# Adding each expert tile's weighted result onto the output in DRAM with an indirect DMA, in place of a last stage that combines stored results

## The edit

`results_dram`, its read-back and the third stage are gone. Each slot's row now carries, besides its numbers and its token, both chosen experts and both weights (261 floats in place of 258). For each tile VectorE picks the weight that belongs to the tile's expert and multiplies it in when it evicts the result; the indirect DMA from GpSimd then adds the 128 rows onto the token's rows of the output in DRAM (`compute_op=ALU.add`), and leaves out rows beyond the last token. A token's two results are in different tiles, so each add waits until the one before it has landed (`added`), and `ys` is written anew when the add of two tiles before has landed. The sum that lay in `acc` for all batches is now kept in DRAM, in the output: each batch loads `x` into `xin` for the first layernorm, again into `x1` for the residual (the addition of the bias on GpSimd comes later, in the next batch's first window), and stores `x1` to the output after the shared expert was added. The last of those stores is issued behind the loads of the first two tiles, and the first add waits for it.

```diff
 GROUPS = BATCH
-W = D + 2
...
 
...
 
-        acc = sb("acc", [P, TOK_TILES, D])
+        xin = sb("xin", [P, TT, D])
...
         chosen = sb("chosen", [P, 2, TT, E])
...
         pad_i = sb("pad_i", [P, E], I32)
-        second = sb("second", [P, TILES])
+        picked = sb("picked", [P, 2])
...
         ys = [sb(f"ys{i}", [P, D]) for i in range(2)]
-        wide = sb("wide", [P, 4, TT * W])
-        pad_rows = wide[:].rearrange("p a (t d) -> p (a t) d", d=W)
-        got = [[wide[:, 2 * i + c, 0:TT * D].rearrange("p (t d) -> p t d", d=D) for c in range(2)] for i in range(2)]
...
-        xs_in, ys_out = [sem(f"xs_in{i}") for i in range(2)], [sem(f"ys_out{i}") for i in range(2)]
+        xs_in, added = [sem(f"xs_in{i}") for i in range(2)], sem("added")
...
-            sp.dma_start(acc[:, 0:TT, :], x_v[0]).then_inc(x_first, 16)
+            def load_x(b):
+                need(sp, xn_ok, b * TT)
+                sp.dma_start(xin[:], x_v[b]).then_inc(x_in, 16)
+
+            def load_residual(b):
+                need(sp, y_dma, 16 * b)
+                sp.dma_start(x1[:], x_v[b]).then_inc(res_in, 16)
+
+            def store_x1(b):
+                sp.wait_ge(acc_ok, 2 * b + 2)
+                sp.dma_start(out_v[b], x1[:]).then_inc(y_dma, 16)
+
+            load_x(0)
             load_ctx(0)
...
-            for b in range(1, BATCH):
-                sp.dma_start(acc[:, b * TT:b * TT + TT, :], x_v[b]).then_inc(x_rest, 16)
...
-            def element(b, last):
+            def element(b, first, last):
                 for w in range(PAIRS):
+                    if w == 0 and not first:
+                        load_residual(b - 1)
+                    if w == 0 and not last:
+                        load_x(b + 1)
+                    if w == PAIRS - 1 and not first:
+                        store_x1(b - 1)
                     if w == 1 and not last:
                         load_ctx(b + 1)
                     if w == 2 and not last:
...
+            load_residual(BATCH - 1)
...
                 need(sp, c_xt, j - 1)
-                need(sp, c_home, j - 1)
+                need(sp, w_pick, j - 1)
                 row = sp.value_load(tile_r_i[0:1, bass.ds(j, 1)], min_val=0, max_val=SPARE + (E - 1) * P)
                 sp.dma_start(xs[i][:], slots_dram[bass.ds(row, P), :]).then_inc(xs_in[i], 16)
...
             for j in range(4):
                 load_tile(j, j % 2)
+                if j == 1:
+                    store_x1(GROUPS - 1)
...
-            for i in range(2):
-                sp.wait_ge(ys_out[i], 16 * TILES // 2)
-            for g in range(GROUPS):
-                if g >= 2:
-                    sp.wait_ge(d_ok, TT * (g - 1))
-                    sp.dma_start(out_v[g - 2], acc[:, (g - 2) * TT:(g - 1) * TT, :]).then_inc(y_dma, 16)
-                sp.dma_start(got[g % 2][0], results_v[0, g]).then_inc(got_in[g % 2][0], 16)
-            for g in range(GROUPS - 2, GROUPS):
-                sp.wait_ge(d_ok, TT * (g + 1))
-                sp.dma_start(out_v[g], acc[:, g * TT:(g + 1) * TT, :]).then_inc(y_dma, 16)
             sp.wait_ge(y_dma, 16 * GROUPS)
+            sp.wait_ge(added, 16 * TILES)
...
             def residual(b):
                 pool.wait_ge(tgbo_ok, 2)
-                pool.wait_ge(xn_ok, b * TT + TT)
-                mine = acc[:, bass.ds(b * TT, TT), :]
-                nc.gpsimd.tensor_tensor(mine, mine, tgbo[:, :].unsqueeze(1).broadcast_to([P, TT, D]), ALU.add
+                pool.wait_ge(res_in, 16 * b + 16)
+                nc.gpsimd.tensor_tensor(x1[:], x1[:], tgbo[:, :].unsqueeze(1).broadcast_to([P, TT, D]), ALU.add
                                         ).then_inc(xres_ok, 1)
...
-                        if w == 0 and t == T_OUT[1] + 2:
-                            residual(b)
+                        if w == 0 and t == T_RES and not first:
+                            residual(b - 1)
...
             norm_pair(BATCH - 1, PAIRS - 1)
+            residual(BATCH - 1)
 
             pool.wait_ge(out_full, 2 * BATCH)
...
                     pool.wait_ge(c_mark, j)
+                    pool.wait_ge(added, 16 * j)
                 nc.gpsimd.tensor_tensor(mark[:, 1:2], minus_half[:, 0:1], minus_half[:, 0:1], ALU.add).then_inc(c_mark, 1)
                 nc.gpsimd.indirect_dma_start(
-                    results_dram, bass.IndirectOffsetOnAxis(ap=home_i[i][:], axis=0), ys[i][:], None
-                    ).then_inc(ys_out[i], 16)
-
+                    out_rows, bass.IndirectOffsetOnAxis(ap=home_i[i][:], axis=0), ys[i][:], None,
+                    bounds_check=TOKENS - 1, oob_is_err=False, compute_op=ALU.add).then_inc(added, 16)
+
+            pool.wait_ge(y_dma, 16 * GROUPS)
             for j in range(2):
                 scatter_tile(j, j)
             with pool.Fori(2, TILES - 1, 2) as j:
...
 
-            for i in range(2):
-                act.wait_ge(ys_out[i], 16 * TILES // 2)
-            for g in range(GROUPS):
-                if g >= 2:
-                    act.wait_ge(d_ok, TT * (g - 1))
-                act.dma_start(got[g % 2][1], results_v[1, g]).then_inc(got_in[g % 2][1], 16)
-
-
         @block.vector
...
             def layernorm1_stats(b):
-                layernorm_stats(b, tile_rows(b), var_half, stat, ln_stat, ln_var, ln_rstd)
+                dve.wait_ge(x_in, 16 * b + 16)
+                layernorm_stats(b, lambda t: xin[:, t, :], var_half, stat, ln_stat, ln_var, ln_rstd)
...
                 dve.wait_ge(xres_ok, b + 1)
-                mine = acc[:, bass.ds(b * TT + 2 * j, 2), :].rearrange("p t d -> p (t d)")
+                mine = x1[:, 2 * j:2 * j + 2, :].rearrange("p t d -> p (t d)")
...
                                             ).then_inc(g_step, 1)
-                    nc.vector.tensor_scalar(wts[:, :, bass.ds(g * TT, TT)], wn[:].rearrange(by_choice), tg[:, 1:2], None,
-                                            ALU.mult).then_inc(g_step, 1)
+                    nc.vector.tensor_scalar(rows[:, :, D + 3:W], wn[:], tg[:, 1:2], None, ALU.mult).then_inc(g_step, 1)
                 elif part == 11:
                     dve.wait_ge(g_step, k + 15)
                     nc.vector.tensor_tensor(comb[:, :, 0:E], pick[:, 0, :, :], pick[:, 1, :, :], ALU.add
...
-                    nc.vector.tensor_copy(rows[:, :, D + 1:W], topf[:, :, 0:1]).then_inc(g_step, 1)
+                    nc.vector.tensor_copy(rows[:, :, D + 1:D + 3], topf[:, :, 0:2]).then_inc(g_step, 1)
                     nc.vector.tensor_scalar(tok[:], tok[:], float(NQ), None, ALU.add).then_inc(tok_ok, 1)
...
                 dve.wait_ge(f2_full, 2 * g + j + 1)
-                mine = acc[:, bass.ds(g * TT + 2 * j, 2), :].rearrange("p t d -> p (t d)")
+                mine = x1[:, 2 * j:2 * j + 2, :].rearrange("p t d -> p (t d)")
...
  
-            def home_tile(j, i):
+            def weigh_tile(j, i):
                 dve.wait_ge(xs_in[i], 8 * (j - i) + 16)
-                nc.vector.tensor_scalar(second[:, bass.ds(j, 1)], xs[i][:, D + 1:W], tile_e[:, bass.ds(j, 1)], float(TOKENS),
-                                        ALU.not_equal, ALU.mult).then_inc(h_step, 1)
-                dve.wait_ge(h_step, j + 1)
-                nc.vector.tensor_tensor(home[:, bass.ds(j, 1)], second[:, bass.ds(j, 1)], xs[i][:, D:D + 1], ALU.add
-                                        ).then_inc(c_home, 1)
+                nc.vector.tensor_copy(home[:, bass.ds(j, 1)], xs[i][:, D:D + 1]).then_inc(c_home, 1)
+                need(dve, w_sum, j)
+                nc.vector.scalar_tensor_tensor(picked[:], xs[i][:, D + 1:D + 3], tile_e[:, bass.ds(j, 1)],
+                                               xs[i][:, D + 3:W], ALU.is_equal, ALU.mult).then_inc(w_pick, 1)
+                dve.wait_ge(w_pick, j + 1)
+                nc.vector.tensor_tensor(weight[:, bass.ds(j, 1)], picked[:, 0:1], picked[:, 1:2], ALU.add
+                                        ).then_inc(w_sum, 1)
 
             def result_tile(j, i, first=False):
                 if not first:
-                    dve.wait_ge(ys_out[i], 8 * (j - i))
+                    dve.wait_ge(added, 16 * (j - 1))
                 dve.wait_ge(c_home, j + 1)
                 nc.vector.tensor_copy(home_i[i][:], home[:, bass.ds(j, 1)]).then_inc(h_out, 1)
                 dve.wait_ge(c_f2, j + 1)
                 dve.wait_ge(h_out, j + 1)
-                nc.vector.tensor_copy(ys[i][:], psY[:, 0:D]).then_inc(c_y, 1)
+                dve.wait_ge(w_sum, j + 1)
+                nc.vector.tensor_scalar(ys[i][:], psY[:, 0:D], weight[:, bass.ds(j, 1)], None, ALU.mult).then_inc(c_y, 1)
 
             dve.wait_ge(tables_ok, 2)
             dve.wait_ge(w_late_in, 16 * (2 * E + 1))
             for j in range(2):
-                home_tile(j, j)
+                weigh_tile(j, j)
                 hidden_tile(j)
-            home_tile(2, 0)
+            weigh_tile(2, 0)
             hidden_tile(2)
             result_tile(0, 0, True)
-            home_tile(3, 1)
```

(58 more changed lines are left out.)

## What the kernel has to compute

```python
def _moe_forward(x, gate_w, w1, b1, w2, b2, ws1, bs1, ws2, bs2):
    ...
    scores = jax.nn.softmax(xf @ gate_w.T, axis=-1)
    topk_w, topk_idx = jax.lax.top_k(scores, TOP_K)
    topk_w = topk_w / (topk_w.sum(-1, keepdims=True) + 1e-20)
    comb = jnp.zeros((T, N_EXPERTS), xf.dtype).at[jnp.arange(T)[:, None], topk_idx].set(topk_w)
    h = jax.nn.relu(jnp.einsum('td,efd->tef', xf, w1) + b1)
    eo = jnp.einsum('tef,egf->teg', h, w2) + b2
    y = jnp.einsum('te,teg->tg', comb, eo)
    y = y + jax.nn.relu(xf @ ws1.T + bs1) @ ws2.T + bs2
...
x = x + jnp.tanh(g_xattn[0]) * _L0_xattn_ref(_layernorm(x, axis=-1), ctx_768, ...)
x = x + jnp.tanh(g_ffn[0]) * _L0_ffn_ref(_layernorm(x, axis=-1), ...)
```

## Where the time went without the edit

| | us |
|---|---|
| time, median of 3 runs (lowest to highest) | 1716.03 (1715.58 to 1716.19) |
| time of the profiled execution | 1715.0 |
| its span in the profile | 1713.2 |
| TensorE matmul busy | 1571.4 (92%) |
| VectorE busy | 868.0 (51%) |
| ScalarE busy | 724.8 (42%) |
| GpSimd busy | 241.6 (14%) |
| granted TensorE clock, mean over the span | 0.976 |

### Profiler output for the unedited kernel

The page is one execution under the profiler, slowest core; times in us unless marked ns, Lnnn a source line. Parts: engine busy times, 40 slices in busy tenths (PEclk is TensorE's granted clock), DMA queues, the critical chain, the costliest instruction groups (busy, mean ns, idle before and its releaser), DMA issues.

```text
span 1713.2 us, 22449 instructions
## 1 busy us (share of the span) xinstructions
PE 1571.4 (92%) x5656; PEld 1043.3 (61%) x5657; DVE 868.0 (51%) x1940; ACT 724.8 (42%) x1190; POOL 241.6 (14%) x304
## 2 busy tenths in 40 slices
PE   2899999999999999999999999999997799999980
PEld 1566666666666666666666666666664467777650
DVE  3466466546644664566366546644552333333326
ACT  2356545445544563555445445544551122222210
POOL 3000010200020001102010200020021222222320
PEclk9899999999999999999999999999998799999995
DMA  6000000100000000001000100000025222222217
GB/s 199 1 13 13 1 13 3 36 0 12 12 25 0 12 12 25 12 0 34 3 12 0 37 0 12 12 25 1 1 83 188 87 59 65 65 61 68 61 58 288
DMA packets 44992, 68.99 MB, mean 40 GB/s; under 512 B 14745, under 2 KB 31266, under 8 KB 44834
## 3 DMA queue, kind: packets, MB, share of 16 engines
q1 hardware_dynamic: 36002, 45.34, 8.4%
q0 software_dynamic: 6528, 17.90, 3.0%
q10 hardware_dynamic: 2432, 5.38, 1.0%
HBM read 44.27 MB, written 24.20 MB: 40 GB/s over the span
## 4 chain that ended last, share of the span: by engine, by line
PE 75%; issue 10%; ACT 5%; DVE 5%; DMA 3%; POOL 2%; ACTq 0%; DVEq 0%; SPq 0%; POOLq 0%
PE bank L1092 19%; PE psMS L1058 8%; PE bank L1080 6%; PE bank L1246 5%; PE bank L1081 5%; PE bank L1262 5%; PE bank L1135 3%; PE bank L1067 3%; PE bank L1021 3%; PE bank L1146 3%; ACT k L483 2%; DMA wide<-results_dram 1%; PE bank L1254 1%; POOL results_dram L446 1%; ACT probs L514 1%
## 5 line engine op out<-in xcount | busy, mean ns | idle before, releaser
L1092 PE MATMUL bank<-probs,v 128*128 128x512 f32 x1024 | 521.8, 591 | 0.0
L514 ACT ACTIVATE probs<-bank 128x512 f32<-128x512 f32 x512 | 297.5, 597 | 357.7 <-PE bank L1081 351.8
L703 DVE TENSOR_REDUCE mhalf<-psMS 128x1 f32<-128x512 f32 x512 | 329.9, 686 | 198.8 <-PE psMS L1058 196.2
L1080 PE MATMUL bank<-q,k 128*128 128x512 f32 x512 | 275.8, 539 | 4.3 <-ACT probs L514 1.0
L1058 PE MATMUL psMS<-k,q 128*128 128x512 f32 x512 | 268.1, 602 | 3.4 <-DVE mhalf L703 2.7
L1058 PEld LDWEIGHTS psMS<-k,q 128*128 128x128 f32 x512 | 157.9, 309 | 107.6 <-issue 45.1
L1092 PEld LDWEIGHTS bank<-probs,v 128*128 128x128 f32 x1024 | 192.6, 188 | 45.0 <-issue 1.4
L1081 PE MATMUL bank<-q,k 128*128 128x512 f32 x512 | 202.0, 395 | 0.0
L692 DVE TENSOR_TENSOR k<-bank,k 64x512 fp32r<-64x512 f32 x128 | 88.1, 688 | 140.7 <-ACT k L483 140.4
L391 POOL TENSOR_TENSOR oT<-oT,rden 128x512 f32<-128x512 f32 x32 | 40.8, 1275 | 829.7 <-DVE rden L718 829.5
L483 ACT CAST k<-bank 64x1024 fp32r<-64x1024 f32 x128 | 128.8, 1006 | 50.0 <-PE bank L1036 48.4
(11 more groups left out here) (165 smaller groups left out, 1770.4 us busy)
## 6 DMA issues: line engine op xcount, KB each, us to landing
xs<-slots_dram SPq DMA_DIRECT2D x72, 129.0 KB, 2.1
acc<-in_x SPq DMA_DIRECT2D x8, 512.0 KB, 6.5
ctx_raw<-in_ctxT SPq DMA_DIRECT2D x8, 512.0 KB, 3.5
ctx_raw<-in_ctxT SPq DMA_DIRECT2D x16, 256.0 KB, 3.9
w<-in_w1T SPq DMA_DIRECT2D x8, 512.0 KB, 9.2
w<-in_w2T SPq DMA_DIRECT2D x8, 512.0 KB, 8.0
wide<-results_dram SPq DMA_DIRECT2D x8, 512.0 KB, 5.6
wide<-results_dram ACTq DMA_DIRECT2D x8, 512.0 KB, 5.0
```

The lines of the kernel that those rows point to most:

```text
L514: nc.scalar.activation(probs[:, s % NP, :], psS[s % 2][:], ACT.Exp, scale=SCALE).then_inc(exp_done, 1)
L703: nc.vector.reduce_max(mhalf[:, h % 2, half, t:t + 1], psMS[:, 512 * half:512 * half + 512], AX.X).then_inc(mx_done, 1)
L1080: nc.tensor.matmul(psS[s % 2][:], k[:, 0, cols], q[:, 0, :], start=True, stop=False)
L1092: nc.tensor.matmul(psO[h % 2][:], v_and_ones, probs[:, s % NP, :], start=(c == 0), stop=(c == CC - 1)).then_inc(pv_done, 1)
```

## Timing with the edit

Change in run time: +0.68%.

The changed kernel takes 1727.07 us (median of 4 runs, 1726.65 to 1730.25), the kernel before beside it 1716.11 us. The ratio is 1.0068, with a 95% interval of 1.0050 to 1.0085: slower by 0.7%. The profiled execution has a span of 1725.1 us, 11.9 us more than before.

The account below looks back on a forecast made before the run. The prediction took TensorE as the expert stage's bound, 4.10 us per tile. From 1716 us it took 43 us for the last stage, giving 1673, and added 17 us for the loop: 1690 us, range 1667 to 1770.

Parts of the forecast that it names:

- the loop: Expert stage: each add issued only after the one before landed; 4.34 us, 0.24 us over the period, times 71: 17 us.
- The last stage goes, 45 us less, about 2 us put back: After the expert stage: read-back, weighting and output store vanish, 45 us; last add's landing and end return about 2 us.
- The period becomes the larger of 4.10 us and the loop: Expert stage: time per tile is TensorE's 4.10 us or the wake, mark, gap and landing together, whichever is larger.
- The add lands after 3.9 us: Expert stage, issue to landing: plain scatter 2.5 us, read and write in series 4.6 us at most, estimate 3.9 us.
- Mark and gap are 0.18 + 0.16 us: GpSimd, expert stage: the mark takes 0.18 us and the gap behind it 0.16 us before each add's issue.
- A longer loop costs what it is long: Expert stage, unsaid: only the loop's 0.24 us over the period was counted, times 71, 17 us.
- The strongest way to the other side: Expert stage: read and write fully in series, landing 4.6 us, loop 5.04 us, kernel 1740 us; slower by over 0.2%: 0.35.
- TensorE's clock might fall in the gaps: Expert stage, slower case: gaps on TensorE could lower its clock and make it worse; no size given.
- The attention part costs nothing: Attention part: residual reloaded, x1 stored per batch, 2 MB less at once in the beginning; counted as zero.

## Review

### Why the prediction was wrong

The forecast was 1690 us, faster; the kernel took 1727.07 us, slower by 0.7%. The measured time lies inside the range that was given (1667 to 1770), but on the other side of no change.

The main cause of the measured outcome: each tile's add to DRAM may be issued only when the last one has landed, and this closed loop takes 4.80 us, where the tiles came every 4.07 us before. That costs 51.7 us in the expert stage, against 41.7 us saved behind it and 1.8 us lost ahead of it. What tips it is a small piece of the loop: the bound of the indices is written to a GpSimd register anew for each tile, which makes the DMA's issue 0.36 us later. With only that write moved out of the stage, the kernel took 1680.84 us, a ratio to before of 0.9784 (0.9764 to 0.9804). The forecast gave the loop 17 us; it cost 51.7 us. The loop was put at 4.34 us and measured 4.80 us: of the 0.46 us between, 0.40 us are the gap ahead of the DMA and 0.08 us the landing, and the wake was 0.02 us shorter.

Step by step:

- *The last stage goes, 45 us less, about 2 us put back.* Nearly right. From the last issue to the end of the span it was 47.6 us before and 5.9 us after, 41.7 us less, where 43 us were forecast.
- *The period becomes the larger of 4.10 us and the loop.* Right in mechanism. The mark on GpSimd waited for the last landing 71 times out of 71, and in the mean 0.08 us to wake, 0.18 us of mark, 0.56 us of gap and 3.98 us to the landing give the measured 4.80 us. With a plain write in place of the add the loop is 3.6 us, shorter than TensorE's 4.1 us, and the kernel took 1676.21 us.
- *The add lands after 3.9 us.* Right as a number: 3.9 us in the median, 3.98 us in the mean, against 2.6 us in the median for the plain write in the same loop. The reason given, that the rows are read before they are written, is not all of it: 0.56 us of the difference are GpSimd's own time for the instruction, 1.56 us against 0.99 us. That the estimate met the median is in part luck, as it knew nothing of this time, and without the delay in the loop the landing is 3.8 us. The Trainium skill, page "Collectives: The Full Stack", section "The bandwidth ceiling: the fold count and why AG ≠ RS ≠ AR", says of the adding step of a ReduceScatter that it needs two source reads and two read descriptors for each chunk. If the same holds for this DMA, GpSimd has more to write per row; 1.56 against 0.99 us fits that, but no run here shows the two reads.
- *Mark and gap are 0.18 + 0.16 us.* This step failed. The 0.16 us was taken from the plain scatter, which has no bounds check. The diff showed the check as a constant at each issue, and a constant there is a register write at each issue: the gap measured 0.52 us. By itself that is 71 x 0.36 = 26 us.
- *A longer loop costs what it is long.* This was assumed without being said, and is also wrong. Without the write the add landed after 3.7 us in the mean, with no turns; with it after 3.8 and 4.4 us in turn, and moving it out gave 46 us, not 26. Putting 0.26 us of other work into the loop of a kernel that adds without the check lengthened the period by 0.49 us and brought the turns back: 1722.33 us against 1686.78 us. What the trace of the change shows is that a tile load of 130.5 KB is in flight beside each add, and that these loads land after 2.8 us in place of 2.1 us. The adds of 4.4 us are those whose tile load was issued 1.25 us after them; where it came 1.5 to 1.6 us after, the add took 3.8 us. The loads are released by VectorE behind its own wait for a landing, so a change of the loop shifts them. Why this distance should matter so much is open.
- *The strongest way to the other side was a landing of 4.6 us.* The side was right, the way was not: the landing was 3.98 us in the mean, and of the 0.46 us by which the loop was longer than forecast 0.40 us lay ahead of the issue.
- *TensorE's clock might fall in the gaps.* It did not; the granted clock is 1.00 from 1400 to 1700 us, with TensorE 94% busy.
- *The attention part costs nothing.* Right to 1.8 us at the first tile's issue. The forecast had the loads at the beginning as 2 MB less; 190 GB/s before and 108 GB/s after, over the first 45 us, make it 3.7 MB, and no time came of it.

Whether all of the cost of adding is the loop is not settled. In a kernel where each tile added to rows of its own and no add waited, the tiles came every 4.28 us and not every 4.10 us, and TensorE spent 14.5 us out of 240 us waiting for late tile loads; it took 1693.77 us. One small VectorE operation had been added there, and its share was not measured. With the write moved out and the loop kept, TensorE waited only 4.0 us in the same stretch. No run shows the loop with the mark taken out of it.

An add must wait for an earlier one that touches the same rows. The Trainium skill, page "DMA: Bandwidth & Descriptors", section "Rules for kernel authors", says that an accumulating DMA reads its destination and writes it later, and that a write of the same bytes in between is lost. No run here shows such a loss. The change waits more often than this asks for: a token's two experts differ, so two tiles of the same expert never touch the same row, and only a tile that follows one of another expert needs the wait. That is read from the code, and no run tried it.

### What to carry to other kernels

Where a DMA must land before the next may be issued, write down every piece between one landing and the next issue, the instruction's operands included, and compare the sum with the period of the engine that bounds. A constant given to such an instruction inside a loop can be a register write in the loop: write it once outside. A delay in such a loop can cost more than its own length, where other transfers are released from the loop and shift with it: here 0.36 us off each of 71 steps, 26 us by themselves, gave 46 us. And ask for each wait which earlier transfer really touches the same bytes.

### What the runs showed of the hardware

- An indirect DMA that adds 128 rows of 1 KB to DRAM keeps GpSimd for 1.56 us and lands after 3.8 us where nothing delays the loop; the plain one 0.99 and 2.6 us (2.5 us before). On its queue the adding kernel has 13,440 packets, the kernel before 6,528: 96 more for each of the 72 tiles. An add's 128 rows go in 128 packets of 1 KB, the plain write's in 32 of 4 KB. The queue's lines (packets, MB, share of 16 engines), changed kernel first:

```profile
q0 software_dynamic: 13440, 16.96, 5.7%
q0 software_dynamic: 6528, 17.90, 3.0%
```

- An add whose rows are all out of bounds still lands only after 2.7 us, so the 128 rows are worth about 1.2 us of the 3.9. The Trainium skill's page "DMA: Bandwidth & Descriptors", section "Anatomy of one DMA — SWDGE (gpsimd) path", puts the fixed part of a DMA that GpSimd issues at about 2 us. The plain writes of the same empty tiles agree with it, at 2.1 us; the adding ones take 0.6 us more, as much as GpSimd's longer time.
- A register write on GpSimd that the profile lists with 29 ns made the next DMA's issue 0.36 us later (gap 0.52 us with it, 0.16 us without).
